# Self-attention projections of two transformer layers in three fp32r passes, values two pairs at a time

## The diff under test

- The first layer norm of L2 and L3 is written three times: as hT, rounded to fp32r (h_hi, a second ACT activation), and as the remainder (h_lo, a DVE subtraction), as the second norm already was.
- The weights of queries, keys and values are rounded to w_hi by ACT and their remainders put into wa_lo, in the place of the weights, by POOL: new jobs WS, four a layer, each for two pairs of heads (128 x 768 elements on each engine). WS 0 and 1 stand before the self-attention, WS 2 and 3 in its steps 1 and 3. w_hi shares its place with buffers of the cross-attention.
- QK of a pair: three fp32r passes of two matmuls of 512 columns in place of two float32 matmuls of 512 columns.
- V: once every second step, for two pairs of heads, four token tiles of three fp32r matmuls of 256 columns, in place of four float32 matmuls of 128 columns every step. The copy from PSUM has 1024 columns for two pairs, where it had 512 for one.
- Cross preparation: one pair a step in steps 6 to 13, in place of two pairs a step in steps 10 to 13; the buffer of spread values holds all 8 pairs.

```diff
--- before.py
+++ after.py
@@ -36,7 +36,7 @@
 ROW_MASK = 25
 BIG = 1e30
 EPS = 1e-5
-ARENA = 134
+ARENA = 150
 
 LN_NAMES = ["l0n1", "l0n2", "l0n3", "l1n", "l2n1", "l2n2", "l2n3", "l3n1", "l3n2", "l3n3"]
 COLS = {}
@@ -147,8 +147,9 @@
             put("DSUM", layer, s - 1)
         put("SC", layer, s, 2)
         put("PV", layer, s, 1)
+        if nxt and s % 2:
+            put("V", layer, s + 1)
         if nxt:
-            put("V", layer, s + 1)
             put("M", layer, s + 1, 2)
...
@@ -366,7 +367,7 @@
         19: {"end": [("LS", 1, 3, 0)]},
         20: {"start": [("LR", 1, 3, 0)], "mid": [("LZ", 1, 3, 0)], "end": [("LNT", 1, 3, 0)]},
         21: {"start": [("F", 1, 0, 0)], "end": [("F", 1, 1, 0)]},
-        22: {"start": [("OUT", 1, 0)], "mid": [("LS", 2, 1, 0)], "end": [("LR", 2, 1, 0)]},
+        22: {"start": [("OUT", 1, 0)], "mid": [("LS", 2, 1, 0)], "end": [("LR", 2, 1, 0), ("WS", 2, 0)]},
         23: {"start": [("LZ", 2, 1, 0)], "mid": [("LNT", 2, 1, 0)]},
     }
     for g in range(ASTEPS):
@@ -381,6 +382,7 @@
     norm(1, 3, 1)
     put("M", 2, 0, 0)
     put("M", 2, 0, 1)
+    put("WS", 2, 1)
     put("V", 2, 0)
     put("LNT", 1, 3, 1)
     put("M", 2, 0, 2)
@@ -398,14 +400,15 @@
                 beside = {"gap1": [("LS", layer, 1, 1)]}
             if s == 1:
                 beside = {"start": [("LR", layer, 1, 1)], "gap2": [("LZ", layer, 1, 1)]}
+            if s == 1:
+                beside["gap0"] = [("WS", layer, 2)]
             if s == 3:
-                beside = {"gap2": [("LNT", layer, 1, 1)]}
+                beside = {"gap0": [("WS", layer, 3)], "gap2": [("LNT", layer, 1, 1)]}
+            if 6 <= s < 6 + PAIRS:
+                beside = {"gap0": [("KV", layer, s - 6)], "gap2": [("G", layer, s - 6)]}
             if s == PAIRS + 1:
-                beside = {"gap0": [("XA", layer, 0)], "gap2": [("LS", layer, 2, 0)]}
-            if 10 <= s < 14:
-                p = 2 * s - 20
-                beside = {"gap0": [("KV", layer, p)], "gap1": [("G", layer, p), ("KV", layer, p + 1)],
-                          "gap2": [("G", layer, p + 1)]}
+                beside["gap0"].insert(0, ("XA", layer, 0))
+                beside["gap2"].append(("LS", layer, 2, 0))
             if s == PAIRS + 2:
                 beside["start"] = [("LR", layer, 2, 0)]
             if s == 14:
...
@@ -453,11 +456,14 @@
         put("OUT", layer, 0)
         put("LNT", layer, 3, 1)
         more = layer + 1 in LAYERS
+        if more:
+            put("WS", layer + 1, 0)
         put("F", layer, 0, 1)
         if more:
             put("LS", layer + 1, 1, 0)
         put("F", layer, 1, 1)
         if more:
+            put("WS", layer + 1, 1)
             put("LR", layer + 1, 1, 0)
             put("LZ", layer + 1, 1, 0)
             put("LNT", layer + 1, 1, 0)
@@ -514,6 +520,11 @@
         return self.count("AP", sec, s, QT - 1 if sec == 0 else 0)
 
 
+def split_norm(layer, n, b):
+
+    return ((layer - LAYERS[0]) * 2 + n - 1) * B + b + 1
+
...
@@ -626,7 +636,7 @@
         psum2 = at("psum2", [P, 2, 2, T])
         hi2 = at("hi2", [P, 2, 2, T], F32R)
         lo2 = at("lo2", [P, 2, 2, T], F32R)
-        v2 = at("v2", [P, 2, QT, P])
+        v2 = at("v2", [P, 2, QT, 2 * P])
         raw2 = at("raw2", [P, 2, T])
         dt2 = at("dt2", [P, 2 * T])
         dr2 = at("dr2", [P, T])
@@ -635,13 +645,22 @@
         kT = at("kT", [P, 2, B * SP_])
         g_hi = at("g_hi", [P, B, H * S], F32R)
         g_lo = at("g_lo", [P, B, H * S], F32R)
+        pts_at = place[0]
         pts = at("pts", [P, 2, CH * P])
         u_all = at("u_all", [P, B, 2, CH * P])
         shared_top = place[0]
+        place[0] = pts_at
+        w_hi = at("w_hi", [P, PAIRS // 2, 3, 2 * P], F32R)
+        assert place[0] <= shared_top
+        place[0] = shared_top
         e2 = at("e2", [P, 4, CH * P])
-        vbz = at("vbz", [P, 2, B, 2 * CH * P])
+        vbz = at("vbz", [P, PAIRS, B, 2 * P])
         w_l3m = at("w_l3m", [P, 3 * F])
         mrow2 = at("mrow2", [P, 2, T], F32R)
+        wa_at = place[0]
+        wa = at("wa", [P, 4, PAIRS * P])
+        place[0] = wa_at
+        wa_lo = at("wa_lo", [P, 3, PAIRS * P], F32R)
         place[0] = 0
         act2 = at("act2", [P, B, FT, T])
         gbuf2 = at("gbuf2", [P, 2, T])
...
@@ -903,6 +924,12 @@
                 pool.tensor_tensor(mine, mine, rows[:, ROWV[name], :].unsqueeze(1).to_broadcast([P, QT, D]),
                                    ALU.add).then_inc(row_added, 1)
 
+            def split_weights(layer, i):
+
+                mine = slice(2 * i * P, 2 * (i + 1) * P)
+                pool.wait_ge(w_rounded, deep.count("WS", layer, i))
+                pool.tensor_tensor(wa_lo[:, :, mine], wa[:, 0:3, mine], w_hi[:, i].bitcast(F32), ALU.subtract).then_inc(w_split, 1)
+
             def scale_pair(layer, s):
...
@@ -959,21 +988,30 @@
             def project_qk(it, layer, s):
                 b, p = divmod(s, PAIRS)
                 if s == 0:
-                    pe.wait_ge(wa_loaded, 64 * (layer - LAYERS[0] + 1))
                     pe.wait_ge(deep_ready, DEEP_READY)
+                if b == 0 and p % 2 == 0:
+                    pe.wait_ge(w_split, deep.count("WS", layer, p // 2))
                 if p == 0:
                     taken(deep.item("LNT", layer, 1, b))
-                w = open_item(it)
-                for j in range(2):
-                    mm = pe.matmul(w[:, j, :], wa[:, j, p * P:(p + 1) * P], hT[:, b * T:(b + 1) * T], start=True, stop=True)
+                w, tokens = open_item(it), slice(b * T, (b + 1) * T)
+                for n in range(3):
+                    if p == 0 and n == 2:
+                        pe.wait_ge(h_split, split_norm(layer, 1, b))
+                    for j in range(2):
+                        high, low = w_hi[:, p // 2, j, p % 2 * P:(p % 2 + 1) * P], wa_lo[:, j, p * P:(p + 1) * P]
+                        left, right = ((high, h_hi), (low, h_hi), (high, h_lo))[n]
+                        mm = pe.matmul(w[:, j, :], left, right[:, tokens], start=(n == 0), stop=(n == 2), skip_group_check=True)
                 mm.then_inc(work_full, 1)
 
             def project_v(it, s):
                 b, p = divmod(s, PAIRS)
                 w = open_item(it)
+                high, low = w_hi[:, p // 2, 2, :], wa_lo[:, 2, p * P:(p + 2) * P]
                 for t in range(QT):
-                    mm = pe.matmul(w[:, 0, t * P:(t + 1) * P], hT[:, b * T + t * P:b * T + (t + 1) * P],
-                                   wa[:, 2, p * P:(p + 1) * P], start=True, stop=True)
+                    tokens = slice(b * T + t * P, b * T + (t + 1) * P)
+                    for n, (left, right) in enumerate(((h_hi, high), (h_hi, low), (h_lo, high))):
+                        mm = pe.matmul(w[:, t // 2, t % 2 * 2 * P:(t % 2 + 1) * 2 * P], left[:, tokens], right,
+                                       start=(n == 0), stop=(n == 2), skip_group_check=True)
                 mm.then_inc(work_full, 1)
 
             def largest_self(it, layer, s, t):
@@ -1016,15 +1054,16 @@
                 n = pair_no(layer, s)
                 pe.wait_ge(st2_taken, deep.st_count("SC", layer, s, u))
                 if u == 0:
-                    taken(deep.item("V", layer, s))
+                    taken(deep.item("V", layer, s // 2 * 2))
                     if n:
                         pe.wait_ge(raw_taken, n)
                     if s == 0 and layer > LAYERS[0]:
                         pe.wait_ge(out_added, deep.count("XA", layer - 1, 2))
                     elif s == 0:
                         pe.wait_ge(o_taken, ASTEPS)
+                c = s % 2 * P
                 for h in range(2):
-                    mm = pe.matmul(oacc[h * HB:(h + 1) * HB, 0, :], v2[:, s % 2, u, h * HB:(h + 1) * HB], probs2[:, u, h, :],
+                    mm = pe.matmul(oacc[h * HB:(h + 1) * HB, 0, :], v2[:, s // 2 % 2, u, c + h * HB:c + (h + 1) * HB], probs2[:, u, h, :],
                                    start=(u == 0), stop=(u == QT - 1), skip_group_check=True, tile_position=(0, h * HB))
                 if u == QT - 1:
...
@@ -1073,10 +1112,9 @@
                 w = open_item(it)
                 for c in range(CH):
                     parts = chunk_parts(c)
-                    at_ = (half * CH + c) * P
                     for q in parts:
                         p = 4 * half + q
-                        mm = pe.matmul(w[:, c // 4, (c % 4) * P:(c % 4 + 1) * P], vbz[:, p % 2, b, at_:at_ + P],
+                        mm = pe.matmul(w[:, c // 4, (c % 4) * P:(c % 4 + 1) * P], vbz[:, p, b, (c - q) * P:(c - q + 1) * P],
                                        wb[:, 3, p * P:(p + 1) * P], start=(q == parts[0]), stop=(q == parts[-1]))
                 mm.then_inc(work_full, 1)
 
@@ -1086,7 +1124,7 @@
                     taken(deep.item("G", layer, PAIRS - 2))
                     taken(deep.item("G", layer, PAIRS - 1))
                 if k % (2 * QT) == 0:
```

(26 more changed lines are left out.)

## What the kernel has to compute

```python
h = _layernorm(x, ln1_g, ln1_b)
x = _attention(h, h, sa_wq, sa_wk, sa_wv, sa_wo, sa_bo) + x
h = _layernorm(x, ln2_g, ln2_b)
x = _attention(h, cond_emb, ca_wq, ca_wk, ca_wv, ca_wo, ca_bo) + x
h = _layernorm(x, ln3_g, ln3_b)
p = h @ ff_w1 + ff_b1
a, gate = (p[..., :D_FF], p[..., D_FF:])
h = a * jax.nn.gelu(gate, approximate=False) @ ff_w2 + ff_b2
return h + x
...
def _attention(xq, xkv, wq, wk, wv, wo, bo):
    q = (xq @ wq).reshape(B, S, N_HEADS, D_HEAD)
    k = (xkv @ wk).reshape(B, T, N_HEADS, D_HEAD)
    v = (xkv @ wv).reshape(B, T, N_HEADS, D_HEAD)
    attn = jnp.einsum('bihd,bjhd->bhij', q, k) * D_HEAD ** (-0.5)
    attn = jax.nn.softmax(attn, axis=-1)
    out = jnp.einsum('bhij,bjhd->bihd', attn, v).reshape(B, S, D_ATTN)
    return out @ wo + bo
```

## Baseline

| what | value |
|---|---|
| median of three runs | 1074.19 us |
| profiled execution: its own time, its span | 1071.67 us, 1069.8 us |
| PE matmul busy over the span | 917.4 us (86%) |
| DVE, ACT, POOL busy | 665.6, 462.6, 372.5 us |
| chain that ended last: PE, DVE, ACT, issue | 66%, 22%, 6%, 4% |
| mean granted TensorE clock, as a share of full speed | 0.948 |
| 400 to 480 us, self-attention of L2: PE busy of 80 us | 80.00 us, clock 1.00 |
| 480 to 560 us, its steps with cross preparation: PE busy of 80 us | 73.39 us, clock 1.00 |
| 760 to 820 us, self-attention of L3: PE busy of 60 us | 59.66 us, clock 1.00 |
| DVE reduction of one M (L1716), 128 x 1024 | 1.222 us |
| POOL addition (L892), 128 x 1024 | 2.361 us |
| ACT copy of a QK result (L1462, 128 x 1024), of a V result (L1465, 128 x 512) | 1.03, 0.60 us |

### Profiler output for the unedited kernel

The page is one execution under the profiler, slowest core; times in us unless marked ns, Lnnn a source line. Parts: engine busy times, 40 slices in busy tenths (PEclk is TensorE's granted clock), DMA queues, the critical chain, the costliest instruction groups (busy, mean ns, idle before and its releaser), DMA issues.

```text
span 1069.8 us, 13856 instructions
## 1 busy us (share of the span) xinstructions
PE 917.4 (86%) x5276; PEld 555.7 (52%) x5276; DVE 665.6 (62%) x1204; ACT 462.6 (43%) x629; POOL 372.5 (35%) x264
## 2 busy tenths in 40 slices
PE   5999977778858999999899687689999998997877
PEld 2555643444534455555455685454555554546764
DVE  6777765565762666666554775447566756547753
ACT  5554553445514444454444243234444454442431
POOL 2242210000011556554445432015566534453320
PEclk9999997899878999999999989889999999998899
DMA  6000001003002000000000220000000000000000
GB/s 212 18 14 20 14 7 33 1 10 112 1 1 69 1 1 1 1 1 1 1 1 1 77 72 1 1 1 1 1 1 2 1 1 1 1 1 1 1 1 20
DMA packets 14301, 18.73 MB, mean 18 GB/s; under 512 B 1851, under 2 KB 11164, under 8 KB 14108
## 3 DMA queue, kind: packets, MB, share of 16 engines
q1 hardware_dynamic: 14236, 17.85, 5.5%
HBM read 14.58 MB, written 0.52 MB: 14 GB/s over the span
## 4 chain that ended last, share of the span: by engine, by line
PE 66%; DVE 22%; ACT 6%; issue 4%; POOL 1%; DVEq 0%; POOLq 0%; ACTq 0%
PE st L1011 11%; PE oacc L1027 10%; PE work L968 5%; PE work L985 4%; DVE mneg L1716 3%; PE work L975 3%; PE oacc L1048 3%; DVE mneg L1661 2%; PE work L1289 2%; PE oacc L1118 2%; PE oacc L1266 2%; PE work L1299 2%; PE oacc L1278 2%; DVE peak L1595 1%; PE work L1238 1%
## 5 line engine op out<-in xcount | busy, mean ns | idle before, releaser
L1716 DVE TENSOR_REDUCE mneg<-work 128x2 f32<-128x1024 f32 x128 | 156.0, 1222 | 97.6 <-PE work L985 97.3
L1393 ACT ACTIVATE probs<-st 128x1024 f32<-128x1024 f32 x128 | 131.0, 1023 | 101.2 <-PE st L1011 101.1
L892 POOL TENSOR_TENSOR psum<-psum,probs 128x1024 f32<-128x1024 f32 x64 | 151.1, 2361 | 66.6 <-ACT probs L1393 63.1
L892 POOL TENSOR_TENSOR psum<-probs 128x1024 f32<-128x1024 f32 x32 | 76.1, 2378 | 199.3 <-ACT probs L1393 199.3
L1027 PE MATMUL oacc<-probs,v 128*64 128x512 f32 x512 | 138.0, 617 | 0.0
L903 POOL TENSOR_TENSOR x_res<-x_res,rows 128x512 f32<-128x512 f32 x20 | 25.8, 1289 | 188.2 <-DVE z L1557 181.4
L1712 DVE TENSOR_TENSOR lo<-work,hi 128x1024 fp32r<-128x1024 f32 x32 | 39.2, 1225 | 74.0 <-ACT hi L1462 73.9
L1661 DVE TENSOR_REDUCE mneg<-work 128x8 f32<-128x616 f32 (+4 forms) x55 | 51.0, 943 | 34.6 <-PE work L1202 22.1
L985 PE MATMUL work<-hi 64*128 64x512 f32 x256 | 65.0, 503 | 6.8 <-DVE lo L1712 5.0
L915 POOL TENSOR_TENSOR e<-e,rsum 128x616 f32<-128x616 f32 x32 | 39.0, 1217 | 80.7 <-DVE rsum L1606 80.7
L968 PE MATMUL work<-hT,wa 128*128 128x512 f32 x128 | 65.6, 636 | 1.2 <-DVE rden L1586 0.9
(11 more groups left out here) (226 smaller groups left out, 1907.3 us busy)
## 6 DMA issues: line engine op xcount, KB each, us to landing
kp<-k SPq DMA_DIRECT2D x32, 64.0 KB, 2.0
wa<-wts_in SPq DMA_DIRECT2D x2, 832.0 KB, 6.6
wb<-wts_in SPq DMA_DIRECT2D x1, 1344.0 KB, 12.1
rows<-rows_in SPq DMA_DIRECT2D x1, 896.0 KB, 6.8
w_l3m<-wts_in SPq DMA_DIRECT2D x1, 768.0 KB, 4.5
w_l2m<-wts_in SPq DMA_DIRECT2D x1, 768.0 KB, 4.1
ks<-k SPq DMA_DIRECT2D x32, 19.5 KB, 1.8
x_res<-x_in SPq DMA_DIRECT2D x2, 256.0 KB, 4.3
```

Of the source, the lines that this page charges most:

```text
L892: pool.tensor_tensor(total, one, probs2[:, u], ALU.add).then_inc(pair_added, 1)
L1393: act.activation(probs2[:, u], st[:, :, :], ACT.Exp, scale=HB ** -0.5).then_inc(st2_taken, 1)
L1716: dve.tensor_reduce(mneg[:, u, 0:HB + 1:HB], w[:, :, :], AX.X, ALU.max, negate=True).then_inc(work_free[it.slot], 1)
```

## On the chip

The edit hardly moved the run time (-0.48%).

The changed kernel took 1068.93 us (median of 20 runs), the kernel before 1074.35 us (median of 20): ratio 0.9952, 95% interval 0.9934 to 0.9970. That is 5.4 us less, where 23 were forecast, and above the forecast range. Its profiled execution took 1066.79 us, with a span of 1065.0 us.

What follows compares the result with a forecast made beforehand. The prediction took PE to set the pace where the change acts. It summed 1074 - 26 (QK and V) - 5 (cross preparation) + 5 (openings) + 3 (last reduction) = 1051 us, range 1040 to 1064.

Steps and rivals of the forecast that it cites:

- DVE, ACT and POOL are each under three quarters, so time taken off PE comes off the end: In the 32 self-attention steps: PE, always busy in 400 to 480 us, sets the pace, so its savings shorten the kernel.
- the margin at the end of a step: At the turn: shorter QK hides less of the last M's reduction (1.22 us); up to 0.2 us a step, 3 us more.
- QK 0.44 and V 0.37 us less a step, 26 us in all: Self-attention projections in fp32r: QK 1.82 to 1.4 us, V 1.4 us for two pairs; 0.8 us x 32 = 26 us less.
- the spread cross preparation wins 5 us: Cross preparation, L2 and L3: one pair a step removes most of the 4.2 us buffer wait; 5 us less for both.
- openings, 5 us more: Opening of each layer: second norm activation, h_lo and first split precede QK; 2 to 3 us a layer, 5 in all.
- The weight splits: Eight added weight splits: estimated at 0.8 us ACT and 1.8 us POOL each, mostly beside PE.
- The rival named, savings turned into waits: Score-buffer loop plus step end already as long as PE's work; splits and norm copies add 8 us: 1082 us; slower 0.03.

## Afterwards

### Why the prediction was wrong

**Main cause.** The change saved about 20 us of PE work, and with the order of jobs it came with, PE waited most of it away for VectorE. In the steps that no longer project values, 1.09 us of PE work were gone from between the second and the third row-maximum matmul, where VectorE has to do 1.2 us of reduction, 2.5 us of transpose and sum of the denominators, and 1.2 us of reduction again. PE's denominator matmul waited 0.5 us in plain steps of this kind and 1.3 us in those that also prepare cross-attention, 12.2 us in both layers. With the transpose and sum moved ahead of the second reduction, where VectorE was idle, and nothing else changed, the changed kernel went from 1068.9 to 1053.3 us; the same move in the kernel before changed its 1074.5 us to 1075.9. With the values alone put back to float32 in every step, those waits were gone as well, and the kernel took 1059.3 us, although PE was busy 5.9 us more. So 15.6 us by the medians, 14.1 between the profiled executions, were lost to this order, and they were lost through the change.

**Step "DVE, ACT and POOL are each under three quarters, so time taken off PE comes off the end".** This is the step that failed. VectorE was busy 66% of the stretch of the kernel before that it was read from (53.2 of 80 us), but it does its jobs in order, and the share says nothing of where in a step they lie. In the trace after, PE had gone on from the third row-maximum matmul at 408.11 us, but its reduction began at 409.48, right behind the sum of the denominators. The Trainium skill states it ("Perfetto Trace Analysis", section "Tensor Engine Instruction (MATMUL, LD_WEIGHTS)"): ScalarE, VectorE and GpSimd take their instructions strictly first in, first out. The trace agrees, by those two times. The prediction asked after the margin at the end of a step, for the last reduction before the turn of the maxima, and allowed 3 us for it; that wait was 0.6 us a layer. It did not ask the same of the middle of the step, although taking the values out of every second step changed just that place. From the start of the second row-maximum matmul PE had 4.8 us of work before the denominator matmul, and 4.8 - 1.09 leaves 3.7. VectorE's row from there took 4.2: 0.5 us until its reduction could start, 3.6 us through the sum, and 0.1 until PE went on. The difference is the wait of 0.5 us. The same row, 403.50 to 407.13 us, was in the trace of before.

**Step "QK 0.44 and V 0.37 us less a step, 26 us in all"** (QK projects queries and keys, V values). Direction right, size too large. The groups saved 1.82 - 1.49 = 0.33 us and 1.09 - 0.80 = 0.29 us, 0.62 x 32 = 20 us. The price of a matmul inside a group was right (0.12 us for 256 columns, 0.23 for 512); what was missed is 0.1 us at the edges of a group, the first of V taking 0.22 us and the last 0.20, and the first two of QK 0.57 us where later pairs took 0.47 and 0.45. The trace of before had such an edge: the first fp32r matmul of 308 columns of a group, behind float32 ones, took 0.23 us from start to start, the next ones 0.14. With the order mended the kernel is 1074.5 - 1053.3 = 21.2 us faster than before. That is a net sum and no measure of the 20 us by itself: waits of 4.2 us a layer for the second key and value preparation went too, those for the wider copy of the values grew by 1.7 us a layer, and the first step of each layer ran at a granted clock of 0.88 where it was 1.00.

**Step "the spread cross preparation wins 5 us".** It won nothing with this order. With two pairs in each of four steps again the kernel took 1068.7 us, against 1068.9. The wait of the second key and value preparation, 4.2 us a layer, did go, as said, but the denominator matmul then waited 5.1 us a layer, and the wait for the wider copy of the values grew from 1.4 to 3.1 us a layer, as said in kind. Where the denominator matmul does not wait, the waits of the preparation are 3.1 us a layer (transpose and sum moved) or 2.8 (values in float32), 5.6 before, so 5.0 to 5.6 us less in both layers. That is about the forecast, but no run isolates what it is worth in time.

**Step "openings, 5 us more".** Too high. The first QK of L2 began 2.2 us later (309.0 against 306.8), as the rounding and the remainder of the norm stand ahead of it (0.77 us on ScalarE, 0.69 on VectorE), but the second QK came only 1.3 us later; between the two QK itself is shorter and the granted clock was 0.76, where it was 0.71, and the two are not separated. In L3 the stretch from the last QK of L2 to the second of L3 took 152.4 us, 153.0 before. The page "VectorE: DVE Perf Modes" of the Trainium skill, in its section on the TRN2 errata, gives (N+151)/0.96 ns for a float32 tensor_tensor; for 512 elements that is 691 ns. The trace agrees with 0.69 us for this subtraction. The weight splits measured 0.84 us on ScalarE and 1.82 on GpSimd, as estimated. What was not in the sum is the lower clock of the first step of each layer, 0.88 against 1.00: some 0.12 x 14.0 = 1.7 us a layer, by estimate.

**The rival named, savings turned into waits.** It was the right mechanism, with the wrong place and price: not the loop through the score buffer and not the end of the step, but VectorE's order in the middle of it; and it took back three fifths (12.2 us by the waits) to three quarters (15.6 by the medians) of PE's saving, not all of it.

Not isolated by a run: what the 3.1 us a layer are worth for which G, the job that multiplies the prepared keys by the query weights, waits on the wider copy of V, present also with the order mended; why the clock is lower in the first step of each layer; and the time in steps 1 and 3, which hold the splits of the later weights: they exceed the other plain steps with V by 0.7 and 1.6 us, where it was 0.3 and 1.2 before.

### What to carry to other kernels

Before work is taken off the busiest engine inside a software-pipelined step, list for each gap of that step what the next engine must do in order between two of its results, and compare it, with the latency at either end, with the busiest engine's work in the same gap: a mean share of 66% hid a row of 4.2 us against 3.7. When a job is made rarer and larger (here V for two pairs every second step), check the steps that are left without it, as it may have been cover for another engine's work. If a wait shows up, look first for an idle place earlier in that engine's order: moving one job gave 15.6 us here.

### What the runs showed of the hardware that was not expected

A group of fp32r matmuls had a price at its edges: in a V of twelve matmuls of 256 columns, ten took 0.12 us from start to start, but the first, behind a float32 group of 64 output columns, and the last, ahead of a group of 64 rows, took 0.22 and 0.20 us. Twelve matmuls so took 1.60 us and not 1.4. Whether the type or the shape of the neighbour makes it was not tested.
